# A preLN hypergraph layer whose stages up to the slot loop run by pairs of batches in one block, with the neighbour mixing moved ahead of the loop

### What is the reference?

```python
h = jnp.maximum(_layernorm(x, axis=-1), 0.0)
x = x + _L0_gnn_ref(h, H, adj, 64, W, W_ind, a_node, a_gn, a_ge, fcW, fcb, av)
...
def _L0_gnn_ref(x, H, adj, nhid, W, W_ind, a_node, a_gn, a_ge, fcW, fcb, av):
    h = x @ W
    s = jax.nn.leaky_relu(h @ a_node, 0.2)
    logits = jnp.where(H.T[None, :, :] > 0, s[:, None, :], NEG)      # 64 edges x 1024 nodes
    alpha = jax.nn.softmax(logits, axis=-1)
    agg = jnp.einsum('ben,bnf->bef', alpha, h)
    beta = jax.nn.sigmoid((h @ a_gn)[:, None, :] + (agg @ a_ge)[:, :, None])
    all_he = jax.nn.elu(beta[..., None] * h[:, None] + (1.0 - beta[..., None]) * agg[:, :, None])
    deg = jnp.maximum(adj.sum(-1), 1.0)[:, None]
    industry = jnp.einsum('nm,bmf->bnf', adj / deg, x @ W_ind)
    se = attn_scores(jax.nn.elu(agg))                                 # tanh(f @ fcW + fcb) @ av
    coefs1 = jax.nn.softmax(jnp.where(H[None] > 0, se[:, None, :], NEG), axis=-1)
    g = jnp.einsum('bne,benf->bnf', coefs1, all_he)
    pair = jnp.stack([industry, g], axis=2)
    coefs2 = jax.nn.softmax(attn_scores(pair), axis=-1)
    return jnp.einsum('bnk,bnkf->bnf', coefs2, pair)
```

### What does the change do?

The blocks up to the slot loop become two. `hypergraph_edges` holds the load, the layer norm, the adjacency, the projection and the softmax over nodes, for pairs of batches: `an_w` is now block diagonal, so that the 64 edges of one batch and the 64 of the next fill the 128 partitions, and one softmax serves two batches. The adjacency goes through a ring of four tiles that lies in the space of `neighbours`, its mask is made on GpSimd, and the projected values for the mixing leave PSUM as high and low parts at once. `hypergraph_table` holds the table of edges, the ranks, and the mixing with the adjacency; the mixing behind the slot loop is gone. The loop itself is kept, except that its scratch `diff` lies in `marks`.

```diff
-def mix(nc, m, ctx, name, values, finish, act_finish=None):
...
+def hypergraph_edges(nc, m, g, d, hyp):
+    QB = B // 2
+    RING = 4
+    w, w_t, vecs = g.w, g.w_t, g.vecs
+    with ExitStack() as ctx:
+        def sb(n, shape, dt=F32):
+            return ctx.enter_context(nc.sbuf_tensor(f"edge_{n}", shape, dt))
+        def sem(n):
+            return nc.alloc_semaphore(f"edge_{n}")
+        adj_ring = hyp.neighbours[:].rearrange("p (r t) b f -> p r (t b f)", r=RING)
+        edge_mask = sb("mask", [P, N])
+        an_w = sb("an_w", [P, P])
...
+        @block.sync
+        def _(sp):
+            def load_adj(t):
+                if t >= RING:
+                    sp.wait_ge(adj_turned, t - RING + 1)
+                    sp.wait_ge(adj_masked, t - RING + 1)
+                    sp.wait_ge(adj_summed, t - RING + 1)
+                sp.dma_start(adj_ring[:, t % RING, :], d["adj"][t * P:(t + 1) * P, :])\
+                  .then_inc(adj_loaded[t % RING], 16)
+            for q in range(QB):
+                sp.dma_start(m.x[:, :, pair(q), :], d["x"][:, :, pair(q), :]).then_inc(x_loaded[q], 16)
+                if q == 0:
+                    sp.wait_ge(cleared, len(g.clear))
+                    for place, src in g.loads:
+                        sp.dma_start(place, src).then_inc(weights_loaded, 16)
+            for t in range(NT):
+                load_adj(t)
...
+            ins.then_inc(built, 1)
+            for t in range(NT):
+                pool.wait_ge(adj_loaded[t % RING], 16 * (t // RING + 1))
+                pool.tensor_scalar(m.mask[:, t, :], adj_ring[:, t % RING, :], 0.0, NEG, ALU.is_le, ALU.mult)\
+                    .then_inc(adj_masked, 1)
...
+            def turn(q):
+                pe.wait_ge(normed, q + 1)
+                if q >= 2:
+                    pe.wait_ge(scaled, q - 1)
+                elif q:
+                    pe.wait_ge(gate_taken, q)
+                for t in range(NT):
+                    ins = pe.transpose(m.ps_score[:, 0, t * P:(t + 1) * P],
+                                       m.h[:, t, pair(q), :].rearrange("p a f -> p (a f)"), m.ident[:])
+                ins.then_inc(x_turned, 1)
+            def turn_adj(t):
+                pe.wait_ge(adj_loaded[t % RING], 16 * (t // RING + 1))
+                if t:
+                    pe.wait_ge(adj_copied, t)
+                if t % 2:
+                    pe.wait_ge(taken, t // 2 + 1)
+                for j in range(NT):
+                    ins = pe.transpose(m.ps_score[:, 1, j * P:(j + 1) * P],
+                                       adj_ring[:, t % RING, j * P:(j + 1) * P], m.ident[:])
+                ins.then_inc(adj_turned, 1)
+            def project(q):
+                pe.wait_ge(x_copied, q + 1)
+                if q:
+                    pe.wait_ge(parted, 2 * q)
+                for t in range(NT):
+                    c = t % 2 * 2 * P
+                    ins = pe.matmul(m.ps_low[:, t // 2, c:c + 2 * P], turned[:, q % 2, t * P:(t + 1) * P],
+                                    w[:, 0:2 * P], start=True, stop=True)
+                    if t % 4 == 3:
+                        ins.then_inc(projected, 1)
+            def spread_scores(q):
+                pe.wait_ge(adj_copied, 2 * q + 1)
+                for k in range(2):
+                    ins = pe.matmul(m.ps_score[:, 1, half(k)], an_w[:], turned[:, q % 2, half(k)],
+                                    start=True, stop=True)
+                ins.then_inc(spread, 1)
+            def find_gate(q):
+                for t in range(NT):
+                    ins = pe.matmul(m.ps_score[:, 0, 2 * t:2 * t + 2], turned[:, q % 2, t * P:(t + 1) * P],
+                                    w[:, 2 * P:2 * P + 2], start=True, stop=True)
+                ins.then_inc(gated, 1)
+            def turn_weights(q):
+                pe.wait_ge(exp_ready, q + 1)
+                pe.wait_ge(gate_taken, min(q + 2, QB))
+                for t in range(NT):
+                    ins = pe.transpose(m.ps_score[:, 0, t * P:(t + 1) * P],
+                                       scores[:, q % 2, t * P:(t + 1) * P], m.ident[:])
+                ins.then_inc(w_turned, 1)
+            def sum_rows(q):
+                pe.wait_ge(w_copied, q + 1)
+                pe.wait_ge(rounded, 2 * q + 2)
+                for t in range(NT):
+                    ins = pe.matmul(m.ps_score[:, 0, 0:P], weights_t[:, q % 2, t, :],
+                                    m.h[:, t, pair(q), :].rearrange("p a f -> p (a f)"),
+                                    start=(t == 0), stop=(t == NT - 1))
+                ins.then_inc(summed, 1)
+            pe.wait_ge(weights_loaded, 16 * len(g.loads))
+            pe.wait_ge(built, 1)
+            rows = w_t[:].rearrange("o a f -> o (a f)")
+            pe.matmul(m.ps_low[:, 0, 0:F], rows, vecs[:, 0:1].to_broadcast([F, F]), start=True, stop=True)
+            pe.matmul(m.ps_low[:, 0, F:F + 1], rows, vecs[:, 1:2], start=True, stop=True)
+            pe.matmul(m.ps_low[:, 0, P:P + F], vecs[:, 2:3].to_broadcast([F, P]), m.ident[0:F, 0:F],
+                      start=True, stop=True).then_inc(folded, 1)
+            pe.wait_ge(placed, 1)
+            for q in range(QB):
+                turn(q)
+                turn_adj(2 * q)
+                project(q)
+                spread_scores(q)
+                find_gate(q)
+                turn_adj(2 * q + 1)
+                if q:
+                    turn_weights(q - 1)
+                    sum_rows(q - 1)
+            pe.wait_ge(scaled, QB - 1)
+            turn_weights(QB - 1)
+            sum_rows(QB - 1)
+            pe.wait_ge(scaled, QB)
+            pe.wait_ge(adj_copied, NT)
+            pe.wait_ge(built, 4)
+            for k in range(2):
+                ins = pe.matmul(m.ps_score[:, 1, k * HALF:k * HALF + QB * F], sel[:, k, :],
+                                pair_rows[:, :, k * F:(k + 1) * F], start=True, stop=True)
+            ins.then_inc(doubled, 1)
...
+            def take_rows(q):
+                for k in range(2):
+                    act.wait_ge(projected, 2 * q + k + 1)
+                    act.copy(m.h[:, tiles(k), pair(q), :].rearrange("p t b f -> p t (b f)"),
+                             project_bank(k, 0, P))
+                    act.copy(value_part(hyp.v_hi, q, k), project_bank(k, P, 2 * P)).then_inc(rounded, 1)
+            def copy_scores(q):
+                act.wait_ge(spread, q + 1)
+                if q >= 2:
+                    act.wait_ge(w_turned, q - 1)
+                act.copy(scores[:, q % 2, :], m.ps_score[:, 1, :]).then_inc(taken, 1)
+            def exp_scores(q):
+                act.wait_ge(masked, q + 1)
+                act.activation(scores[:, q % 2, :], scores[:, q % 2, :], ACT.Exp, scale=-1.0,
+                               bias=neg_max[:, q:q + 1], accum_out=row_sum[:, q:q + 1]).then_inc(exp_ready, 1)
+            def copy_weights(q):
+                act.wait_ge(w_turned, q + 1)
+                if q >= 2:
+                    act.wait_ge(summed, q - 1)
+                act.copy(weights_t[:, q % 2, :, :].rearrange("p t e -> p (t e)"), m.ps_score[:, 0, :])\
+                   .then_inc(w_copied, 1)
+            square(0)
+            root(0)
+            square(1)
+            for q in range(QB):
+                copy_turned(q)
+                copy_adj(2 * q)
+                take_rows(q)
+                if q == 0:
+                    root(1)
+                copy_scores(q)
+                copy_adj(2 * q + 1)
+                exp_scores(q)
+                if q:
+                    copy_weights(q - 1)
+                if q + 2 < QB:
+                    square(q + 2)
+                    root(q + 2)
+            copy_weights(QB - 1)
...
+            def part_values(q):
+                for k in range(2):
+                    dve.wait_ge(rounded, 2 * q + k + 1)
+                    dve.tensor_tensor(value_part(hyp.v_lo, q, k), project_bank(k, P, 2 * P),
+                                      value_part(hyp.v_hi, q, k), ALU.subtract).then_inc(parted, 1)
+            def mask(q):
+                dve.wait_ge(taken, q + 1)
+                s = scores[:, q % 2, :]
+                link(dve.scalar_tensor_tensor(out=s, in0=s, scalar=0.2, in1=s, op0=ALU.mult, op1=ALU.max))
+                if q == 0:
+                    dve.wait_ge(built, 3)
+                dve.tensor_tensor_reduce(s, s, edge_mask[:], -1.0, HUGE, ALU.add, ALU.min,
+                                         neg_max[:, q:q + 1]).then_inc(masked, 1)
...
+            centre(0)
+            spread_out(0)
+            finish(0)
+            dve.wait_ge(folded, 1)
+            dve.wait_ge(built, 2)
+            for k in range(2):
+                rows = slice(k * F, (k + 1) * F)
+                dve.tensor_copy(an_w[rows, rows], m.ps_low[rows, 0, 0:F])
+                dve.tensor_copy(w[rows, 2 * P + k:2 * P + k + 1], m.ps_low[rows, 0, F:F + 1])
```

(233 more changed lines are left out.)

389 lines of the change are left out of this document (123 added, 266 removed).

### What does the profiler show before the change?

One profiled execution on the slowest core, in us unless ns is written; L12 is line 12 of the kernel. 1 busy time (PEld: TensorE's weight loads), 2 busy tenths in 40 slices (PEclk: granted clock), 3 DMA queues, 4 the chain that ended last, 5 costly groups with the idle time before them and its releaser, 6 DMA issues. The chain is left out here.

```text
span 2383.1 us, 61686 instructions
## 1 busy us (share of the span) xinstructions
PE 2077.2 (87%) x26510; PEld 1370.8 (58%) x26510; DVE 2068.9 (87%) x2791; ACT 1395.7 (59%) x2215; POOL 918.3 (39%) x526
## 2 busy tenths in 40 slices
PE   3858887647878779999999999999999999998886
PEld 2644545434547556666666666666666666665654
DVE  7558873658965669999999999999999999999995
ACT  2422221248963156776776766666666766776784
POOL 0029990013640024444444444444444444442221
PEclk8869998867888879999999999999999999999997
DMA  3000000043420132111121121021211210122432
GB/s 122 1 1 0 0 0 1 2 79 63 75 37 2 22 78 51 38 42 42 38 51 28 35 49 42 29 55 38 51 34 37 51 42 29 33 55 51 76 68 46
DMA packets 172949, 94.76 MB, mean 40 GB/s; under 512 B 158520, under 2 KB 159736, under 8 KB 172304
## 3 DMA queue, kind: packets, MB, share of 16 engines
q1 hardware_dynamic: 172688, 90.94, 17.2%
HBM read 80.09 MB, written 10.83 MB: 38 GB/s over the span
## 5 line engine op out<-in xcount | busy, mean ns | idle before, releaser
L603 ACT ACTIVATE x_sb<-x_sb,hid_neg_max 128x1024 f32<-128x1024 f32 x576 | 661.7, 1154 | 288.8 <-DVE hid_neg_max L518 288.5
L527 DVE STREAM_TRANSPOSE hid_weights_t<-x_sb 128x1024 f32<-128x1024 f32 x576 | 709.5, 1232 | 1.6 <-ACT x_sb L603 1.2
L518 DVE CUSTOM_DVE_ANT_0 x_sb<-ps_score,adj_mask,row_scale 128x1024 f32<-128x1024 f32 x512 | 636.4, 1243 | 16.9 <-PE ps_score L386 15.8
L406 PE MATMUL ps_low<-hid_weights_t,hid_x_rep 32*64 32x256 f32 x18432 | 576.2, 383 | 10.2 <-ACT hid_share L633 9.7
L386 PE MATMUL ps_score<-hid_y_hi,hid_xs 128*128 128x512 f32 x1152 | 524.1, 455 | 32.8 <-DVE hid_neg_max L518 27.2
L406 PEld LDWEIGHTS ps_low<-hid_weights_t,hid_x_rep 32*64 32x64 f32 x18432 | 392.4, 132 | 168.3 <-issue 96.6
L386 PE MATMUL ps_score<-hid_y_lo,hid_xs 128*128 128x512 f32 x1152 | 459.0, 398 | 0.0
L713 POOL TENSOR_TENSOR hid_z<-hid_z,hid_inv_cols 128x1024 f32<-128x1024 f32 x64 | 194.3, 3035 | 552.2 <-ACT hid_z L611 552.2
L386 PEld LDWEIGHTS ps_score<-hid_y_hi,hid_xs 128*128 128x128 f32 x1152 | 218.4, 190 | 259.9 <-issue 153.6
L386 PEld LDWEIGHTS ps_score<-hid_y_lo,hid_xs 128*128 128x128 f32 x1152 | 219.7, 191 | 44.4 <-issue 15.1
L705 POOL TENSOR_TENSOR hid_y_wide<-hid_y_wide,hid_y_hi 128x1024 f32<-128x1024 f32 x64 | 153.7, 2402 | 194.5 <-ACT hid_y_wide L594 194.5
(11 more groups left out here) (330 smaller groups left out, 3132.8 us busy)
## 6 DMA issues: line engine op xcount, KB each, us to landing
hid_inv_cols<-hid_inv_rows SPq DMA_DIRECT2D x64, 512.0 KB, 3.7
hid_x_rep<-hid_row_space SPq DMA_DIRECT2D x64, 256.0 KB, 5.8
gat_x_rep<-gat_row_space SPq DMA_DIRECT2D x32, 256.0 KB, 5.4
adj_rows<-in_adj SPq DMA_DIRECT2D x8, 512.0 KB
gat_e_wide<-gat_e_space SPq DMA_DIRECT2D x8, 512.0 KB, 6.4
marks<-hid_mark_rows SPq DMA_DIRECT2D x8, 512.0 KB, 4.8
x_sb<-in_x SPq DMA_DIRECT2D x2, 1024.0 KB, 6.3
gat_row_space<-gat_wh SPq DMA_DIRECT2D x8, 256.0 KB, 4.3
```

What stands on the lines that cost most here:

```text
L406: ins = pe.matmul(m.ps_low[c * F:(c + 1) * F, a, 0:NT * Q], x_rep[a * Q:(a + 1) * Q, batch_of(g) % 2, b, :], weights_t[a * Q:(a + 1) * Q, ...
L518: dve.tensor_tensor_reduce(ring[:, i % RING, :], m.ps_score[:, i % 2, :], mask, scale, HUGE, ALU.add, ALU.min, neg_max[:, g % 2, t:t + 1]) ...
L527: dve.transpose(weights_t[:, g % 2, :, t, :], ring[:, i % RING, :].rearrange("p (b j) -> p b j", j=Q)).then_inc(tile_turned, 1)
L603: act.activation(ring[:, i % RING, :], ring[:, i % RING, :], ACT.Exp, scale=-1.0, bias=neg_max[:, g % 2, t:t + 1], accum_out=row_sum[:, g ...
```

### What were the times without the change?

| | |
|---|---|
| time, median of 3 runs | 2384.14 us (2382.97 to 2387.27) |
| time of the profiled execution | 2385.27 us |
| span of the profiled execution | 2383.1 us |
| PE busy | 2077.2 us (87%) |
| DVE busy | 2068.9 us (87%) |
| ACT busy | 1395.7 us (59%) |
| POOL busy | 918.3 us (39%) |

### What happened to the run time?

Faster: a run takes 1.8% less time than it did.

The changed kernel takes 2342.84 us (median of 4 runs, 2339.97 to 2344.2) against 2385.56 us before: ratio 0.982, 95% interval 0.9803 to 0.9837, 42.7 us less. Its profiled execution has a span of 2342.5 us at a mean granted clock of 0.939.

The account below looks back on a forecast made before the run. Before the slot loop no one engine was the bound: PE, ACT and DVE hand batches on. Loop start 113 + 42 = 155 us saves 10 us, behind it 36, together 46: 2338 us, range 2318 to 2358.

Parts of the forecast that it names:

- Behind the loop, 36 us: After the slot loop: the mixing stage that stands alone there, 36 us, goes completely.
- the case that the prediction feared: Pairs' chain 35 us each at lower clock, slot loop losing a quarter of its speed: some 2400 us; slower 0.03.
- The table block, 42 us: New table block before the slot loop: 32.5 us of mixing matmuls, about 8 us of its own, estimated 42 us.
- The edge block, 113 us: Edge block of four pairs, each one chain across engines: 107 us in all plus 6 us for the clock.
- 23 us for the first pairs and 17 for the last: Edge block: time put on one pair's chain of steps across the engines, 23 us for first pairs, 17 for last.
- the 6 us set aside for the clock: Edge block: 6 us more on top of 107 us for a clock below full speed.
- The start of the loop, 10 us earlier: Slot loop starts at 113 + 42 = 155 us instead of 165, 10 us earlier.
- Half as many softmaxes: Edge block: exponential and masking, 1.15 and 1.22 us for each of eight batches, now run four times.

Follow-up runs that it names:

- run 4: Not a follow-up run: the words come from "The exponential and the masking run 4 times instead of 8", a count of executions in the changed kernel.

### Why was the prediction right, and which terms were off?

The prediction was 2338 us, range 2318 to 2358, by one sum: edge block 113 us, table block 42 us, so that the slot loop starts 10 us earlier, and 36 us less behind the loop. Measured: 2342.84 us, 42.7 us less than before.

**The main cause.** About half of the gain is the mixing with the adjacency, which stood alone behind the slot loop for 35.3 us and now fills idle time of PE in the table block (the small table of edges with their ranks). With only the mixing put back behind the loop the kernel took 2360.59 us, 17.8 us of the 42.7 lost again (ratio 0.9899 against 0.982 and, timed once more, 0.9813: 19 to 21 us). In the traces the mixing costs 33.1 us when alone and 9.8 us inside the table (46.0 us with it, 36.2 without). Joining the ranks to the table is worth some 4 us more (2365.05 against 2360.59 us). A second part of similar size, 20 us, is all that remains when both mixing and ranks stand apart (2365.05 us, ratio 0.9916): edge stages 9.2 us shorter, ranks and table in a row 7.8 us, high and low parts made on the way 2.2 us. Taken from the other side, the old edge blocks with the new table gave 2359.58 us (ratio 0.9896), so the new table with the mixing is worth 25 us without the pairs. The two halves sum to 45 us, the whole is 43: within the noise they add up, and the 2.2 us of the high and low parts are in both.

**Behind the loop, 36 us.** Right: 35.3 us in the trace before, nothing after. The mixing's 128 matmuls had next to nothing beside them, and the loop itself kept its length (196.7 us before, 197.4 and 197.1 after). So the case that the prediction feared, pairs of 35 us each and a loop that lost a quarter of its speed, did not come; with its own terms (three intervals of 35 us in place of 23, 23 and 17, and a quarter of 197 us, 42 and 49 us on top of 2338) it would have been some 2430 us, not the 2400 it names.

**The table block, 42 us.** Under-sized by 4 us: 46.0 us, in a second trace 45.9. The estimate added PE's matmuls (32.5 us for the mixing, 8 for the rest) and 1.5 us for all waits. In the trace PE is busy 41.8 us, 32.7 for the mixing and 9.1 for the rest, and idle 4.3 us. So the matmuls were near, 1.3 us under, and the term for the waits was 2.8 us too small. One order on DVE makes nearly all of that. The stores of the mixed rows begin only after four pairs of steps for `best`, and PE's two banks are full until then. Timeline of PE in the changed kernel:

```profile
143.70 0.39 PE L2057 MATMUL ps_low<-hyp_v_lo,adj_t_sb 128*128 128x512 f32 x1
146.75 0.50 PE L2057 MATMUL ps_low<-hyp_v_hi,adj_t_sb 128*128 128x512 f32 x1 [2.66 <-DVE hyp_neighbours L2099]
...
148.26 0.63 PE L2057 MATMUL ps_low<-hyp_v_hi,adj_t_sb 128*128 128x512 f32 x1
...
150.97 0.39 PE L2057 MATMUL ps_low<-hyp_v_lo,adj_t_sb 128*128 128x512 f32 x1
```

PE waits 2.66 us for DVE (`divide(3)`), and from 147.41 us to 150.7 us the matmuls behind the wait take 0.63 us instead of 0.39: they start every 0.43 us instead of 0.23, which is some 1.7 us more. The wait is in every trace of this block, the slow matmuls are not. In a variant that is altered only in the edge block, where DVE takes the norm of the pair after next ahead, the table block has the same wait and none of them:

```profile
132.31 0.50 PE L2058 MATMUL ps_low<-hyp_v_hi,adj_t_sb 128*128 128x512 f32 x1 [2.67 <-DVE hyp_neighbours L2100]
132.65 0.40 PE L2058 MATMUL ps_low<-hyp_v_lo,adj_t_sb 128*128 128x512 f32 x1
132.89 0.39 PE L2058 MATMUL ps_low<-hyp_v_hi,adj_t_sb 128*128 128x512 f32 x1
```

There the block took 44.4 us, with PE busy 40.2 us at a clock of 1.00. With the edge blocks of before ahead of it, it took 47.6 us, with PE busy 43.3 us at 0.93. PE's idle time was 4.2 to 4.3 us in all four traces, so what differs between these four lengths is how fast the matmuls ran. That another order of DVE would give the wait back was not tried.

**The edge block, 113 us.** The sum was near (115.0 us in one trace of the changed kernel, 108.7 in another), and its reason was tested: a chain ties every pair, and the square and root of the pair after next stand ahead of the next copy of turned rows on ACT. With the order on DVE altered, so that centring and variance of that pair no longer wait behind the sum of the pair before and an adjacency row sum, the kernel took 2331.24 us, 8 to 10 us less than the changed kernel by ratios, and the block 100.6 us. But the terms inside were off against each other, so that the near sum is in part luck. From one projection to the next the estimate had 23 us for the first pairs and 17 for the last; the starts of the projections in the trace are 19.8, 27.0 and 22.0 us apart (23.0, 42.8, 69.8 and 91.7 us). And the 6 us set aside for the clock were too few: against 3.72 us for a projection and 2.05 us for a sum of rows at full clock, the later projections and sums lose 7.7 us in the second trace and 11.9 in the first.

**The start of the loop, 10 us earlier.** It came 3.9 us earlier in the first trace of the changed kernel (161.0 against 164.9 us) and 10.3 us earlier in the second (154.6). The second meets the forecast only because an edge block 4.3 us under its term and a table block 3.9 us over its own cancel.

**Half as many softmaxes.** The prediction gave this no sum of its own, and the traces bear that out as far as they go. The exponential and the masking run 4 times instead of 8, but merging them with norm, adjacency and projection in one chain leaves the edge stages at 107.7 to 115.0 us against 117.1. The edge stages are bound by hand-overs: PE was busy 17.9 of the 27 us between 63 and 90 us, DVE 11.9, ACT 12.0. No run kept single batches in the merged block, so what the pairs bring by themselves is not shown.

**A reading that fell.** The expectation for the kernel with the old edge blocks took 115.0 us, the edge block's end in one trace, as the length of that code. It is one draw: four traces with this very block end it at 107.7, 107.9, 108.7 and 115.0 us. The kernel came out at 2359.58 us, 11 us above the 2349 us expected.

**The clock.** TensorE's granted clock has two levels, 1.2 and 2.4 GHz, and was low where PE was mostly idle. Table block without the mixing: PE busy 16.6 of 36 us, clock 0.56. With it: 41.8 of 46 us, clock 0.96. So the mixing also speeds up the table's own matmuls, which are busy 9.1 us instead of 16.6. By the Trainium skill, page "TensorE: Matmul & The Clock Gate", section "What's actually happening", the slow state is the default and activity releases it; the two stretches agree with that. A single wait decides less: behind the one of 2.66 us most matmuls took 0.63 us until 150.7 us and 0.39 us from there on, but in the kernel with the norm ahead 0.39 to 0.40 us from the second one on.

### What carries over to other kernels?

A stage of dense matmuls that stands alone is best moved beside a chain of small steps that leaves PE idle, if its inputs are ready that early: here 33.1 us of matmuls cost 9.8 us there. The queue that frees its PSUM banks should then be served between the small steps, since one late store cost 2.7 us of waiting in all four traces, and slow matmuls behind it in three (1.7 us in the first). That serving it earlier gives this back is expected and was not run. In a chain over several engines, put the work for a later step into the gap where its engine waits anyway: one order on DVE was worth 8 to 10 us. And a block's length should not be taken from one trace: the same edge block took 107.7 to 115.0 us.

### What did the runs show of the hardware?

GpSimd takes 3.63 us for the adjacency mask of one tile (median) where DVE took 0.68 us before, and beside it some DVE instructions are longer. The four maskings of the scores in one trace of the changed kernel, with min, median and max in ns:

```profile
L1933 DVE CUSTOM_DVE_ANT_0 edge_scores<-edge_scores,edge_mask x4: 1224/1225/1943, 33.3 to 99.5; 128x1024 f32<-128x1024 f32 x4
```

The one of 1943 ns ran at 33.3 us, while GpSimd made its first four masks (21.6 to 36.7 us). In the kernel with the norm ahead three of the four took 1.94 us, all three beside such masks. The Trainium skill, page "SBUF — State Buffer", section "Who interferes with whom", says that a DVE instruction with two SBUF inputs contends with a GpSimd instruction that reads SBUF. This masking reads scores and mask from SBUF, and its rows agree in part. In the five traces of the edge block by pairs all 13 maskings with no GpSimd mask beside them took 1.22 to 1.23 us. Of the seven that lay wholly beside one, four took 1.94 us and three 1.22 to 1.23 us (the first masking in the second trace of the changed kernel and in both kernels with the mixing put back). What decides between the two is open.

A long wait of PE can be paid twice. In the changed kernel (second trace) it was 5.39 us of waiting, and then 6.31 us for a projection that takes 3.72 us when the wait is 0.23 us; in the other three traces with this wait the projection took 6.27 to 6.55 us. After the shorter wait of 2.67 us in the table block the matmuls stayed fast in one trace of four.
